# Dense stage of a two-layer gated cross-attention block: transposed memory kept in DRAM, router logits by column quarters, two layer norms on ScalarE

**Trace summary.** One profiled execution on the slowest core, in us unless ns is written; L12 is line 12 of the kernel. 1 busy time (PEld: TensorE's weight loads), 2 busy tenths in 40 slices (PEclk: granted clock), 3 DMA queues, 4 the chain that ended last, 5 costly groups with the idle time before them and its releaser, 6 DMA issues. The chain is left out here.

```text
span 1948.4 us, 28891 instructions
## 1 busy us (share of the span) xinstructions
PE 1803.9 (93%) x10088; PEld 1351.5 (69%) x10088; DVE 1368.3 (70%) x2579; ACT 739.4 (38%) x1406; POOL 531.4 (27%) x367
## 2 busy tenths in 40 slices
PE   4999999999978999999999625999999999999996
PEld 2555555555537898898988524888888878888885
DVE  6888889888756888888887555675555555555643
ACT  2666667667652222222222102333333323233321
POOL 4233332223220000000000003244444343535342
PEclk9999999999998999999999656999999999999998
DMA  6454555444501111101111122233334433334231
GB/s 179 125 132 114 127 133 128 118 114 115 145 9 44 44 48 50 65 32 65 45 52 66 45 85 82 92 113 103 114 103 134 122 101 120 119 98 125 92 105 25
DMA packets 116491, 181.59 MB, mean 93 GB/s; under 512 B 31128, under 2 KB 31128, under 8 KB 116384
## 3 DMA queue, kind: packets, MB, share of 16 engines
q1 hardware_dynamic: 99872, 145.04, 25.6%
q0 software_dynamic: 7808, 18.36, 4.5%
q10 hardware_dynamic: 8704, 16.78, 2.3%
HBM read 104.36 MB, written 25.17 MB: 66 GB/s over the span
## 5 line engine op out<-in xcount | busy, mean ns | idle before, releaser
L488 DVE TENSOR_REDUCE maxima<-ps_s 128x1 fp32r<-128x512 f32 x512 | 317.7, 684 | 76.1 <-PE ps_s L553 68.3
L1467 POOL TENSOR_TENSOR w_lo<-w_raw,w_hi 128x512 fp32r<-128x512 f32 x128 | 223.5, 1746 | 429.0 <-ACT w_hi L1460 417.2
L395 ACT ACTIVATE probs<-ps_st 128x512 f32<-128x512 f32 x512 | 272.1, 605 | 110.2 <-PE ps_st L561 110.2
L1675 DVE CAST hidden_hi<-hidden 128x512 fp32r<-128x512 f32 x128 | 56.8, 444 | 304.2 <-ACT hidden L1625 155.3
L1625 ACT ACTIVATE hidden<-ps_h 128x512 f32<-128x512 f32 x128 | 76.6, 599 | 462.2 <-PE ps_h L1748 462.2
L553 PE MATMUL ps_s<-k_stack,q_stack 96*128 96x512 f32 x512 | 237.2, 469 | 14.4 <-DMA q_stack<-q_nat 9.5
L553 PEld LDWEIGHTS ps_s<-k_stack,q_stack 96*128 96x128 f32 x512 | 158.2, 309 | 117.0 <-DVE maxima L488 61.4
L1474 DVE TENSOR_TENSOR w_lo<-w_raw,w_hi 128x512 fp32r<-128x512 f32 x128 | 217.1, 1697 | 0.0
L561 PE MATMUL ps_st<-q_stack,k_stack 97*128 97x512 f32 x512 | 205.2, 404 | 6.0 <-DMA q_stack<-maxima 4.4
L1748 PE MATMUL ps_h<-rows_t_hi,w_hi 128*128 128x512 f32 x512 | 206.0, 402 | 4.8 <-issue 3.4
L1748 PE MATMUL ps_h<-rows_t_lo,w_hi 128*128 128x512 f32 x512 | 203.8, 398 | 0.0
(11 more groups left out here) (235 smaller groups left out, 3447.9 us busy)
## 6 DMA issues: line engine op xcount, KB each, us to landing
w_raw<-in_L_ffn_W SPq DMA_DIRECT2D x64, 1024.0 KB, 7.4
k_stack<-k_nat SPq DMA_DIRECT2D x128, 128.0 KB, 2.6
q_stack<-q_nat SPq DMA_DIRECT2D x120, 128.0 KB, 2.6
ctx_nat<-in_ctx SPq DMA_DIRECT2D x32, 256.0 KB, 3.0
k_stack<-k_nat SPq DMA_DIRECT2D x128, 64.0 KB, 2.2
mem_raw<-in_ctx SPq DMA_DIRECT2D x16, 512.0 KB, 3.7
xhat_d<-xhat ACTq DMA_DIRECT2D x16, 512.0 KB, 3.6
out_x<-x_res ACTq DMA_DIRECT2D x16, 512.0 KB, 4.4
```

Of the source, the lines that this page charges most:

```text
L395: nc.scalar.activation(probs[:, k % 2, h, :], ps_st[n % RING][:], ACT.Exp, scale=SCALE).then_inc(ring_read, 1)
L488: nc.vector.tensor_reduce(maxima[:, h, j:j + 1], ps_s[n % RING][:], AX, ALU.max).then_inc(reduced, 1)
L1467: self.nc.gpsimd.tensor_tensor(self.w1[1][:, r], self.raw(t)[0], self.w1[0][:, r], ALU.subtract).then_inc(self.w1_lo_done, 1)
```

**Old kernel.**

| | us |
|---|---|
| time, median of 3 runs (lowest, highest) | 1952.7 (1950.58, 1953.82) |
| profiled execution: its own time / its span | 1950.66 / 1948.4 |
| busy over the span: PE / DVE / ACT / POOL | 1803.9 / 1368.3 / 739.4 / 531.4 |
| from 545 to 1066 us: PE / DVE / ACT / POOL | 502.6 / 420.9 / 144.8 / 43.7 |
| from 800 to 840 us (40 us): PE / DVE / ACT / POOL | 39.96 / 34.10 / 9.52 / 2.40 |

**Computes.**

```python
x = x + tanh(g_xattn[0]) * L0_xattn(layernorm(x), ctx, ctx)
x = x + tanh(g_ffn[0])   * L0_ffn(layernorm(x), W_up, W_down, W_gate, W_expert)
x = x + tanh(g_xattn[1]) * L1_xattn(layernorm(x), ctx, mask)
x = x + tanh(g_ffn[1])   * L1_ffn(layernorm(x), Wg, bg, W1, W2)

# L0_ffn: relu(x @ W_up.T) @ W_down.T + sum(softmax(top2(x @ W_gate.T))) * (x @ W_expert)
# L1_xattn: softmax(where(mask, x @ mem.T / sqrt(512), -1e30)) @ mem, per sequence, one head
# L1_ffn: logits = x @ Wg + bg (4 experts); top 2; each expert takes the 1024 tokens with the
#         highest weight: gelu(tok @ W1[i]) @ W2[i] * p, added to those rows
```

**Patch.** In the attention, GpSimd, TensorE and VectorE keep their work; the transposed context `v_nat`, which was scaled by the gate as it was copied, is now copied unscaled and stored to DRAM (`memt_d`, 256 KB per tile), and the gate is applied when `ps_od[0]` is evacuated. In the dense stage the transposed memory is loaded from there into the space of the raw up weights instead of being transposed on TensorE; ScalarE makes its hi half in one pass and GpSimd the lo half. The router logits are made as four products (one for each 128 features) into four 32-row quarters of a PSUM bank, and two small products with a selection matrix `pick` add the quarters. Norms 1 and 3 move from VectorE to ScalarE, for which VectorE makes `shift` = -mean * rstd at the end of its body.

```diff
 # attention
+            def store_v(t):          # SyncE, behind move_max(t + 1, 2)
+                sp.wait_ge(ring_read, v_item(t) + 1)
+                sp.dma_start(memt_d[t], v_nat[:, t % 2].rearrange("p m r -> p (m r)")).then_inc(v_stored[t % 2], 16)
...
 # dense stage, SyncE
-                    wait(sp, memt_ps, 2 * s)
+                    wait(sp, memt_lo, s)
+                    sp.dma_start(memt_raw, memt_t[bass.ds(s, 1)].rearrange("o p u f -> (o p) u f")
+                                 ).then_inc(memt_loaded, 16)
...
 # GpSimd
+                pool.wait_ge(memt_hi, b + 1)
+                wait(pool, scores_ps, b)
+                nc.gpsimd.tensor_tensor(mem_t[1][:].rearrange("p k (u s) -> p k u s", u=U), memt_by_k,
+                                        mem_t[0][:].rearrange("p k (u s) -> p k u s", u=U), ALU.subtract
+                                        ).then_inc(memt_lo, 1)
...
 # ScalarE
+            def norm(n, b, dst, done, ready):
+                act.wait_ge(shift_done, done)
+                for u in range(U):
+                    nc.scalar.activation(dst[:, u, :], x_tile(b, u), ACT.Identity, scale=rstd[:, n - 1, u:u + 1],
+                                         bias=shift[:, n - 1, u:u + 1]).then_inc(ready, 1)
...
             def body(s, f, a, r, more):
                 b = s - 1
+                if r:
+                    q = s - 2
+                    wait(act, xhat_stored, 16 * q)
+                    wait(act, xt3_ps, 2 * q)
+                    norm(3, q, xhat3, s + 1, xhat3_ready)
+                if f and more:
+                    wait(act, xt1_ps, 2 * s + 2)
+                    norm(1, s + 1, xhat1, s + 1, xhat1_ready)
+                if a:
+                    act.wait_ge(memt_loaded, 16 * b + 16)
+                    wait(act, scores_ps, b)
+                    nc.scalar.activation(mem_t[0][:].rearrange("p k (u s) -> p k u s", u=U), memt_by_k, ACT.Copy
+                                         ).then_inc(memt_hi, 1)
+                if r:
+                    act.wait_ge(xhat3_ready, U * q + U)
+                    act.dma_start(xhat_t[bass.ds(q, 1)].rearrange("o p u d -> (o p) u d"),
+                                  xhat3[:]).then_inc(xhat_stored, 16)
+                    act.dma_start(out_t[bass.ds(q, 1)].rearrange("o p u d -> (o p) u d"),
+                                  x_res[:, bass.ds(U * q, U), :]).then_inc(x_stored, 16)
                 if f:
                     for n in range(2):
                         act.wait_ge(up_ps, 2 * s + n + 1)
                         nc.scalar.activation(hid[0][:, 2 * n:2 * n + 2, :], halves(2 + n), ACT.Relu
                                              ).then_inc(hid_hi, 1)
...
-                    for n in range(2):
-                        act.wait_ge(memt_ps, 2 * b + n + 1)
-                        nc.scalar.activation(mem_t[0][:, 2 * n:2 * n + 2, :], halves(6 + n), ACT.Copy
-                                             ).then_inc(memt_hi, 1)
...
+                    act.wait_ge(parts_ps, q + 1)
+                    wait(act, route_ps, q)
+                    nc.scalar.activation(route_part, halves(6)[:, 0, :], ACT.Copy).then_inc(part_ready, 1)
...
 # VectorE
+            def shifts(number):
+                dve.wait_ge(chain, RSQRT_STEPS * (number + 1))
+                nc.vector.scalar_tensor_tensor(out=shift[:], in0=mean_var[:, :, :, 0], scalar=-1.0, in1=rstd[:],
+                                               op0=ALU.mult, op1=ALU.mult).then_inc(shift_done, 1)
...
-                    for n in range(2):
-                        lo_part(mem_t, 6 + n, n, mem_t[0], memt_hi, 2 * b + n + 1, memt_lo)
...
-                    norm(3, q, xhat3, number - 1, xt3_ps, 2 * q)
-                if f and more:
-                    norm(1, s + 1, xhat1, number - 1, xt1_ps, 2 * s + 2)
...
                 if f:
                     norm(2, s, xhat2, number, xt2_ps, 2 * s)
+                if f or a:
+                    shifts(number)
...
 # TensorE
-                    transposes(mem_raw, 6, memt_ps)
...
                 if f:
                     down(s, 1)
+                if r:
+                    q = s - 2
+                    pe.wait_ge(xt3_ready, 2 * q + 2)
+                    pe.wait_ge(sm_step, 4 * b + 1 if a else 4 * b)
+                    for k in range(K):
+                        mm = nc.tensor.matmul(halves(6)[STRIPE * k:STRIPE * k + STRIPE, 0, :], w["route"][:, k, :],
+                                              xt3[:, k, :], start=True, stop=True)
+                    mm.then_inc(parts_ps, 1)
...
-                    for u in range(U):
-                        for k in range(K):
-                            mm = nc.tensor.matmul(ps[:, 5, R * u:R * u + R], xt3[:, k, P * u:P * u + P],
-                                                  w["route"][:, k, :], start=(k == 0), stop=(k == K - 1))
-                    mm.then_inc(route_ps, 1)
                 if f and more:
                     xt1_transposes(s + 1)
+                if r:
+                    pe.wait_ge(part_ready, q + 1)
+                    for u in range(U):
+                        mm = nc.tensor.matmul(ps[:, 6, S + R * u:S + R * u + R], route_part[:, P * u:P * u + P],
+                                              pick[:], start=True, stop=True)
+                    mm.then_inc(route_ps, 1)
```

More of the change, by code:

```diff
@@ L137, in build_constants, with column_attention @@
     return c
-def column_attention(nc, c, x_in, ctx_in, x_res, weights, raw, raw_loaded):
+def column_attention(nc, c, x_in, ctx_in, x_res, weights, raw, raw_loaded, memt_d):
     D = x_in.shape[2]
@@ L194, in column_attention @@
         stacked = [sem(f"stacked{n}") for n in range(3)]
+        v_stored = [sem(f"v_stored{n}") for n in range(2)]
         max_row = [[sem(f"max_row{n}_{h}") for h in range(HEADS)] for n in range(2)]
@@ L303, in _ @@
                 move_max(t + 1, 2)
+                store_v(t)
                 if t % QUAD == 1 and t // QUAD + 3 < QUADS:
@@ L310, in _ @@
                                      ).then_inc(raw_loaded[n], 16)
+            for n in range(2):
+                sp.wait_ge(v_stored[n], 16 * (TILES // 2))
         @block.gpsimd
@@ L386, in v_copy @@
                 wait(act, pv_done, NT * (t - 1))
+                wait(act, v_stored[t % 2], 16 * (t // 2))
                 nc.scalar.activation(v_nat[:, t % 2].rearrange("p m r -> p (m r)"), ps_st[n % RING][:],
-                                     ACT.Copy, scale=c["gates"][:, 0:1]).then_inc(ring_read, 1)
+                                     ACT.Copy).then_inc(ring_read, 1)
             def exps(t, k, h):
@@ L403, in evacuate @@
                     wait(act, scaled_done, t - 1)
-                nc.scalar.activation(dst[:, t % 2, :], ps_od[bank][:], ACT.Copy).then_inc(evacuated, 1)
+                nc.scalar.activation(dst[:, t % 2, :], ps_od[bank][:], ACT.Copy,
+                                     scale=1.0 if bank else c["gates"][:, 0:1]).then_inc(evacuated, 1)
             k_hi(0)
@@ L593, in _, with dense_and_memory @@
             values(TILES - 1, NT - 1)
-def dense_and_memory(nc, c, w, t, raw, raw_loaded, x_res, xhat_d, out, logits):
+def dense_and_memory(nc, c, w, t, raw, raw_loaded, x_res, xhat_d, memt_d, out, logits):
     ctx_in, mask_in = t["ctx_2048"], t["mask_BxS2_bk0"]
@@ L618, in dense_and_memory @@
     out_t = row_major(out).rearrange("(b u p) d -> b p u d", u=U, p=P)
+    memt_t = memt_d.rearrange("(b u) p f -> b p u f", u=U)
+    STRIPE = P // K
     with ExitStack() as ctx:
@@ L637, in dense_and_memory @@
         mem_raw = sb("mem_raw", [P, U, D])
+        memt_raw = raw["up"][:, 0:U, :]
+        route_part = raw["up"][:, U, 0:S]
+        pick = sb("pick", [P, R])
+        shift = sb("shifts", [P, 3, U])
         mem = pair("mem", [P, U, D])
@@ L668, in dense_and_memory @@
         UP_SPLIT, ALL_SPLIT = K + 1, 2 * K + 2
+        memt_loaded, route_cleared, pick_ready = sem("memt_loaded"), sem("route_cleared"), sem("pick_ready")
+        parts_ps, part_ready, shift_done = sem("route_parts_ps"), sem("route_part_ready"), sem("shift_done")
         mem_loaded, mask_loaded = sem("mem_loaded"), sem("mask_loaded")
@@ L674, in dense_and_memory @@
         xt2_ps, xt2_hi, xt2_lo = sem("xt2_ps"), sem("xt2_hi"), sem("xt2_lo")
-        memt_ps, memt_hi, memt_lo = sem("memt_ps"), sem("memt_hi"), sem("memt_lo")
+        memt_hi, memt_lo = sem("memt_hi"), sem("memt_lo")
         mem_hi, mem_lo = sem("mem_hi"), sem("mem_lo")
@@ L718, in _ @@
                          ).then_inc(expert_loaded, 16)
-            sp.dma_start(w["route"][:], t["L1_ffn_Wg"].rearrange("(k p) n -> p k n", p=P)).then_inc(route_loaded, 16)
             sp.dma_start(w["route_bias"][:], bass.AP(tensor=t["L1_ffn_bg"].tensor, offset=0, ap=[[0, P], [1, R]])
+                         ).then_inc(route_loaded, 16)
+            sp.wait_ge(route_cleared, 1)
+            sp.dma_start(w["route"][:, :, 0:R], t["L1_ffn_Wg"].rearrange("(k p) n -> p k n", p=P)
```

(62 more changed lines are left out.)

**Effect.** Slower: a run takes 3.6% more time than it did.

| | before | after |
|---|---|---|
| time, median (lowest to highest), us | 1953.26 (1950.58 to 1954.79), 4 runs | 2023.29 (2022.53 to 2024.14), 4 runs |
| span of the profiled execution, us | 1948.4 | 2020.9 |
| first product of the dense stage starts at | 584.79 | 590.35 |
| last logits of the dense stage written at | 1118.1 | 1194.0 |
| PE / DVE / ACT / POOL busy, us | 1803.9 / 1368.3 / 739.4 / 531.4 | 1805.3 / 1326.6 / 788.2 / 567.3 |

The ratio is 1.036, 95% interval 1.0342 to 1.0378: slower. Of the 72.5 us by which the span grew, the attention stage has 5.6, the dense stage 70.3 (603.65 instead of 533.31 from its first product to its last logits), and what follows took 3.4 less, for which no run shows a reason.

What follows compares the result with a forecast made beforehand. TensorE bounds the dense stage if fed on time; ScalarE's new order makes the down product 3.4 us late per block. For 14 full blocks that is 48 us, less about 2 at the first and last: 1998 us, range 1976 to 2014.

Steps and rivals of the forecast that it cites:

- the sum: Dense stage: 3.4 us per block for 14 full blocks, 48 us, less about 2 us, giving 1998 us.
- The main cause: ScalarE's new order: moved norms and memory copy ahead of the hid_hi relu delay the down product to about 847.4 from 843.98.
- The length of the delay: Down product of each full dense block starts at about 847.4 instead of 843.98, 3.4 us per block.
- The four norm halves: ScalarE, ahead of the relu: about 2.1 us, from 1.09 us for a pass over 128x1024.
- the two DMA issues: ScalarE, ahead of the relu: 0.39 us each, adding up to 0.8 us.
- The first and last blocks give 2 us back: Dense stage: the shortened first and last blocks take about 2 us off the 48 us loss.
- The router saving earns nothing: Shortening the 1.85 us router product saves nothing; the readout still waits for VectorE's probs_t_lo, ending at 831.76.
- The transposes' 0.84 us "absorbed": TensorE, per block: removing eight memory transposes, about 0.84 us, is absorbed before the delayed down product starts.
- The rival outcome of 1927 us: ScalarE has hid_lo on time; 16 times 0.84 plus some 0.75 us router work gained; faster by over 0.2%: chance 0.12.
- The attention's stores cost about nothing: Attention stage: the extra stores cost about nothing, as TensorE sets its pace there.

**Why the prediction was right in direction and too small in size.**

The forecast was slower, 1998 us with a range to 2014; measured were 2023.3. The direction and the mechanism of the delay held. The size did not: the step that failed is the sum, which priced the delay of the down product by its length alone and left out that TensorE's matmuls run slower after such a wait. That term measured 25 us.

- **The main cause, as forecast.** The change puts two layer norms, two stores and the memory copy ahead of the relu in ScalarE's list, and the norms wait for an operation that VectorE does only when the up product is nearly over. With only the norms and stores moved behind the relu, everything else as changed (the order mended, below), the kernel took 1952.2 instead of 2023.3 us. That order alone is worth the whole loss.
- **The length of the delay: right in sum, in part by luck.** I expected the down product 3.4 us later. From the last readout matmul to the first down matmul it was 9.44 us before and 12.95 after, 3.5 more. With the slow matmuls behind the wait taken out by filling it, a block took 3.4 us more than before, as forecast. Two errors in the parts cancelled. The four norm halves took 2.84 us (878.28 to 881.12), not 2.1, because one takes 0.80 us and not half of a pass of 1.09 over twice the elements; in return the two DMA issues, put at 0.8, ran beside them and cost nothing that the timeline shows. The Trainium skill, "ScalarE: Activation LUTs", section "What ACT_TABLE_LOAD costs", gives 186 ns plus 0.833 ns per element for an activation and about 93 ns more for each per-partition pointer operand; for 512 elements with scale and bias in SBUF that is an estimate of 0.80 us, and the trace agrees (0.804 us mean of the norm halves).
- **The term that was missing: the clock.** After the gap of 4.3 us the next 7 to 12 matmuls of the block start 0.43 us apart instead of 0.23, and the granted clock of 40 us stretches was 0.91 or 0.96 where it had been 1.00. With the gap filled by 17 matmuls that nobody reads the clock stayed at 1.00, and the kernel took 2004.1 us, 19.2 less. Even that is too low a price, as the filling also stood in the first block, where there was hardly a wait to fill. A full block took 30.44 us before, 33.82 with the filling and 35.76 in the changed kernel: 3.4 us of it are the wait and 1.9 the slow matmuls, which makes 25.2 us over the 13 blocks measured. The Trainium skill, "TensorE: Matmul & The Clock Gate", section "Part 1: The HAM clock gate", says that the throttled state is the default and that activity releases it, between 1.2 and 2.4 GHz; both runs agree with that: the lower level after 4.3 us without work, the upper one with the gap filled. Waits of 0.7 and 0.9 us, with the order mended, left the granted clock at 1.00. With this term the sum would have read 1998 + 25 = 2023, the measured time; that it comes so close is luck, as the 5.6 us that the attention lost and the 3.4 us that the stages behind gained were in no sum either.
- **"The first and last blocks give 2 us back": roughly right.** 14 blocks of 5.3 would be 74.5 us, and the dense stage grew by 70.3.
- **The router saving earns nothing: right.** From the start of the softmax transposes and router products to the readout it was 3.11 us before (828.78 to 831.89) and 3.14 after (865.37 to 868.51). The readout waits 0.70 us for VectorE's probs_t_lo in the changed kernel, and in the one with the order mended.
- **The transposes' 0.84 us "absorbed": right, but for more than the reason given.** They would not have paid with the delay away either. In the kernel before, hid_lo was ready 0.15 us ahead of the down product, so the product could hardly have started earlier. With the order mended TensorE waits 0.86 us for hid_lo where it used to transpose; VectorE, held up beside GpSimd, also came later to hid_lo there. The rival outcome of 1927 us, all matrix savings collected, was not reached by either kernel that took the norms out of the relu's way: behind it on ScalarE 1952.2, back on VectorE 1948.4.
- **The attention's stores cost about nothing: right for the stores**, which alone made 1951.3 us. The stage still ended 5.6 us later, and the cause of that is not shown; the gate's move, which made the evacuation slower (0.69 instead of 0.60 us) and the copy of v_nat faster (0.60 instead of 0.69), was not tried alone.

**What to carry to other kernels.**

An engine with much idle time is not free to take work: what counts is what stands behind the new work in its list, and how late the new work's own input comes. Here ScalarE idled 10 us per block, then did work that nobody needed soon ahead of the one pass that TensorE waited for. And before pricing removed work on a full TensorE, look at the two ends beside it: if the next product's input lands within 0.2 us of its start, the removed work was covering a latency, and turns into a wait of its own length. When a new wait of some us opens on TensorE, add the slow matmuls behind it (here 1.9 us on a wait that cost 3.4) to its length.

**What the runs showed of the hardware that was not expected.**

- A useless load can pay: 17 matmuls of 0.24 us in each gap took 19 us off the kernel; the granted clock stayed at 1.00 instead of 0.91 to 0.96.
- A VectorE operation on 2 elements per partition can last until GpSimd's two-input pass beside it ends. In the kernel with the order mended it took 1.90 us (1.87 mean of 14) beside a GpSimd pass of 2.39, and 0.23 us where GpSimd was idle. Not every operation is stretched: in the same pass a reciprocal of the same size took 0.16 us, and in the changed kernel hid_lo took its usual 1.29 beside GpSimd. The Trainium skill, "GPSIMD Engine Reference", section "8. Key points", says that GpSimd shares its SBUF interfaces with VectorE and names VectorE instructions in a two-port mode or with two SBUF inputs as those that contend. In the kernel before, the stretched one was a multiply with two SBUF inputs, 2.0 us on average, and the trace agrees; with the order mended it was a one-input multiply by a per-partition value, and no run shows in which mode that ran. The second GpSimd pass, which the change added, brought a second stall.
- Four products of 32 columns of weights into four 32-row quarters of a bank, 256 moving columns each, take 0.57 us of TensorE in all (865.37 to the next start at 865.94), where eight products with 128-column weights and 4 moving columns took 1.7 (829.28 to 830.98). The two small products that add the quarters take another 0.5 (867.30 to 867.81).
